# A graph layer whose gathers wait for another engine's work: the wait moved to a later matmul of a step seven behind

## The edit

Each step gets a mark: one matmul of the picks of step h, the last piece that is at least three pieces before the step's last and does not end a round, raises a new semaphore. The gathers of group v wait for the mark of step v - 7, where they waited for the transposes of group v - 12. Ahead of the loop the gathers of the fifth, sixth, seventh and eighth slot wait for the 5th, 12th, 19th and 25th bank of node terms, and the slots after it for the 25th.

```diff
+    EARLY, BANKS_A_SLOT = 4, 7
...
+    PIECES_IN = {}
+    for piece in range(PICKS * NP):
+        PIECES_IN.setdefault(spot(piece), []).append(piece)
+
+    def ends_round(piece):
+        r, c = PIECES[piece % NP]
+        return (r, c + 1) not in PIECES
+
+    NEAR_END, BEHIND = 3, 7
+    MARK_AT = {}
+    for g, of_step in PIECES_IN.items():
+        able = [piece for piece in of_step if not ends_round(piece)]
+        if able:
+            MARK_AT[g] = ([piece for piece in able if piece <= of_step[-1] - NEAR_END] or able)[-1]
+    MARKED = set(MARK_AT.values())
+
+    def marks(g):
+        return sum(h <= g for h in MARK_AT)
...
             for g in range(S):
+                if g >= EARLY:
+                    pool.wait_ge(s_node, min(len(BANKS), (g - EARLY) * BANKS_A_SLOT + 5))
                 fill(0, g, tiles_of(g))
...
                 def refill(k, v, tiles):
 
-                    pool.wait_ge(s_in_T, done(k, v - S))
+                    pool.wait_ge(s_mark, marks(v - BEHIND))
                     pool.nop(nofuse=True)
                     fill(k, v, tiles)
 
                 for g in range(S, FULL):
                     refill(0, g, tiles_of(g))
-                pool.wait_ge(s_in_T, FULL - S + 1)
+                pool.wait_ge(s_mark, marks(FULL - BEHIND))
...
                 if done_with:
                     last.then_inc(s_round, 1)
+                elif n * NP + piece in MARKED:
+                    last.then_inc(s_mark, 1)
```

More of the change, by code:

```diff
@@ L131, in picked @@
         return g in PICK_OF
+    PIECES_IN = {}
[13 more added lines that the diff above has]
+        return sum(h <= g for h in MARK_AT)
+    assert BEHIND < S - 2 and marks(S - BEHIND) > 0
     def tiles_of(g):
@@ L291, in gnn_layer @@
         s_round = sem("round_done")
+        s_mark = sem("pieces_near_end")
         s_picked = sem("rows_picked")
```

## The program it belongs to

```python
m_in = concat([x[src], x[dst], edge_attr])            # 400000 x (64 + 64 + 16)
h = silu(m_in @ W1 + b1)
messages = silu(h @ W2 + b2)
agg = segment_sum(messages, dst, num_segments=12500)
node = silu(concat([x, agg]) @ W3 + b3)
out = layernorm(x + node)
```

## Where the time went without the edit

| | us |
|---|---|
| time, median of 3 runs (3504.11 to 3506.12) | 3505.51 |
| the profiled execution, its time / its span | 3505.19 / 3503.3 |
| TensorE busy in the span (95%) | 3339.3 |
| VectorE busy (80%) | 2787.8 |
| GpSimd busy (75%) | 2626.1 |
| ScalarE busy (30%) | 1059.2 |

### Its profile

One profiled execution on the slowest core, in us unless ns is written; L12 is line 12 of the kernel. 1 busy time (PEld: TensorE's weight loads), 2 busy tenths in 40 slices (PEclk: granted clock), 3 DMA queues, 4 the chain that ended last, 5 costly groups with the idle time before them and its releaser, 6 DMA issues. The chain is left out here.

```text
span 3503.3 us, 55765 instructions
## 1 busy us (share of the span) xinstructions
PE 3339.3 (95%) x19180; PEld 2573.2 (73%) x19180; DVE 2787.8 (80%) x4834; ACT 1059.2 (30%) x1714; POOL 2626.1 (75%) x2785
## 2 busy tenths in 40 slices
PE   4999999999999999999999999999999999999996
PEld 3777777777777777777777777777777777777775
DVE  5788888888888788877778787788877888777786
ACT  3322233322323232232322323223232322323223
POOL 7777777777777777777777777777777777777775
PEclk9999999999999999999999999999999999999998
DMA  7112121221212122122121212112121221221111
GB/s 178 36 36 47 36 42 35 44 40 35 49 35 42 35 42 42 35 42 42 38 40 35 46 38 42 35 36 49 35 42 35 42 42 36 42 42 38 39 29 30
DMA packets 323693, 149.52 MB, mean 43 GB/s; under 512 B 213054, under 2 KB 278623, under 8 KB 323414
## 3 DMA queue, kind: packets, MB, share of 16 engines
q0 software_dynamic: 88800, 91.11, 13.7%
q1 hardware_dynamic: 232774, 54.48, 7.3%
q10 hardware_dynamic: 1840, 0.34, 0.1%
HBM read 136.09 MB, written 9.62 MB: 42 GB/s over the span
## 5 line engine op out<-in xcount | busy, mean ns | idle before, releaser
L519 POOL DMA_INDIRECT edge_in<-in_x_dram,src_i x2775 | 2624.9, 946 | 847.5 <-issue 819.2
L1117 PE MATMUL pick_ps<-parts,rows_T 128*128 128x512 f32 (+1 forms) x9100 | 2141.1, 389 | 21.8 <-DVE kept L880 11.7
L1117 PEld LDWEIGHTS pick_ps<-parts,rows_T 128*128 128x128 f32 x9100 | 1627.8, 188 | 387.7 <-issue 19.0
L618 ACT ACTIVATE z_ps<-z_ps,zero_col 128x512 f32<-128x512 f32 x391 | 258.9, 662 | 2206.8 <-DVE z_ps L811 2206.8
L811 DVE TENSOR_TENSOR z_ps<-z_ps,b_rep 128x512 f32<-128x512 f32 x391 | 273.3, 699 | 542.4 <-PE z_ps L1078 542.2
L1055 PEld LDWEIGHTS in_ps<-ident,edge_in 128*128 128x128 f32 x3128 | 337.9, 141 | 406.3 <-issue 310.7
L1055 PE MATMUL in_ps<-ident,edge_in 128*128 128x128 f32 x3128 | 426.5, 280 | 80.7 <-DMA edge_in<-in_x_dram,src_i 52.4
L610 ACT COPY in_T<-in_ps 128x1024 f32<-128x1024 f32 x391 | 396.2, 1013 | 154.1 <-PE in_ps L1055 151.9
L1078 PEld LDWEIGHTS z_ps<-w_bd,h_T 128*128 128x128 f32 x3128 | 409.5, 192 | 42.2 <-DVE pair L834 11.0
L1078 PE MATMUL z_ps<-w_bd,h_T 128*128 128x128 f32 x3128 | 417.5, 277 | 8.9 <-DVE pair L834 8.9
L1072 PE MATMUL z_ps<-in_T,w_in 128*64 128x512 f32 x782 | 407.9, 603 | 1.2 <-ACT in_T L610 1.2
(11 more groups left out here) (104 smaller groups left out, 1120.6 us busy)
## 6 DMA issues: line engine op xcount, KB each, us to landing
edge_in<-in_x_dram,src_i POOLq DMA_INDIRECT x2775
ea<-in_edge_attr_dram SPq DMA_DIRECT2D x48, 512.0 KB, 4.5
w_in<-node_terms SPq DMA_DIRECT2D x391, 12.0 KB
node_terms<-h_T SPq DMA_DIRECT2D x12, 256.0 KB
node_terms<-lot_T SPq DMA_DIRECT2D x12, 256.0 KB, 2.4
y<-in_x_dram SPq DMA_DIRECT2D x15, 192.0 KB, 3.0
term<-node_terms SPq DMA_DIRECT2D x15, 192.0 KB, 3.2
out_dram<-y SPq DMA_DIRECT2D x15, 192.0 KB
```

What stands on the lines that cost most here:

```text
L519: pool.indirect_dma_start(out=edge_in[:, to_slot, t, XS], out_offset=None, in_=x[:, :], in_offset=bass.IndirectOffsetOnAxis(ap=indices[:, ...
L1117: last = nc.tensor.matmul(pick_ps[at % PICK_BANKS][:, 0:(b - a) * H], rows_T[:, n % ROW_SETS, c, :], parts[:, j, a:b, :].rearrange("p k f ...
```

## On the chip

About level: a run takes 0.16% more time than it did.

| | before | after |
|---|---|---|
| time, median (40 runs each) | 3505.62 us | 3510.92 us |
| ratio, 95% interval | | 1.0016 (1.0011 to 1.002) |
| span of the profiled execution | 3503.3 us | 3509.2 us |
| GpSimd busy | 2626.1 us | 2627.1 us |
| TensorE busy | 3339.3 us | 3341.7 us |

The account below looks back on a forecast made before the run. The prediction took the queue of gathers on GpSimd to bound the kernel. Waits of 4.3 us before group 12 and 0.2 us before group 13 add 4.5 us: 3505.5 becomes 3510.0 us, range 3507.0 to 3513.0.

Parts of the forecast that it names:

- the queue of gathers bounds the kernel: GpSimd's gathers run without a break: 2624.9 us of work and 847.5 us of idle, mostly fixed 0.30 us gaps, make 3472.4 us.
- a stand-still is added whole: Time for which the gather queue on GpSimd stands still is added to the kernel's end.
- group 12 would be the one to wait: First new wait in the loop: group 12, beginning at 123.20 before, would begin at 127.5, 4.3 us lost.
- group 13 by very little: Group 13 waits for the ninth piece of step 6, 136.1 plus 0.3 wake-up against its turn at 136.2: 0.2 us more.
- the queue then falls behind the marks: After group 13, a TensorE step takes 8.43 us and seven gathers 8.73, so the queue waits no more.
- The sum, 4.5 us: Waits of groups 12 and 13 together: 4.3 + 0.2 = 4.5 us, taking 3505.5 to 3510.0 us.
- the mis-sized term: Wake-up from the marked matmul of step 5 to group 12's first gather, put at 0.3 us, like a gap between gathers.
- the forecast 127.5: Start of group 12's gathers: eighth of twelve pieces of step 5 at 127.2, with the 0.3 wake-up 127.5.
- the waits ahead of the loop are free: Ahead of the loop hardly anything waits: 0.2 us at the seventh slot, which only shorten the next wait.
- The danger named: TensorE comes to step 5 some 3 us later, group 12 waits 7.3 us: 3513 us; slower by over 0.2% had chance 0.13.
- Cheaper gathers: Only cheaper gathers on GpSimd could take time away; faster by over 0.2% had chance 0.05.

## Review

### Why the prediction was right

The main cause of the 5.3 us is one wait. GpSimd issues 2775 gathers (each an indirect DMA for one tile of 128 edges) back to back, one each 1.25 us, until 29 us before the end of the kernel. With the change it stands still for 5.05 us before the gathers of group 12, and 0.16 us before those of group 13, until TensorE has done the matmuls of steps 5 and 6 that raise the new semaphore (the marks); together 5.2 us. Nothing makes up for it, since TensorE runs out of gathered rows later on: it waits for none between 200 and 1000 us and for 9.2 us between 1000 and 1400 us, and its busy time in 400 us falls from 396.8 to 385.4 us. This was shown by runs: with the waits for marks at groups 12 and 13 alone the kernel lost 6.7 us (ratio 1.0018, 1.0009 to 1.0028). With the old waits for groups 12 to 35 and the new ones everywhere else it lost nothing that can be told from zero (0.9999, 0.999 to 1.0008). With marks one step later the gap was 14.9 us and the loss 14.5 us; with marks one step earlier there was no gap and no loss that can be told from zero (1.0003, 0.9994 to 1.0012).

Point by point:

- That the queue of gathers bounds the kernel, and a stand-still is added whole, was right. The page hides it: GpSimd is 75% busy and TensorE 95%. But the 847.5 us of idle before gathers were 0.30 us each, and busy and idle together covered the kernel up to its last 30 us. The Trainium skill ("Perfetto Trace Analysis", section "Identifying the Most-Contended Engine") names the engine of highest occupancy as the one to look at, and takes occupancy as a fair measure for GpSimd. Here the measurement decides otherwise: VectorE is busier, with 80%, and in six traces no gather began less than 0.30 us after the end of the one before it, so that the gap after every 0.94 us has to be counted with the gather.
- That group 12 would be the one to wait, and group 13 by very little, was right; so was that the queue then falls behind the marks. Seven gathers take 8.75 us and a step of TensorE 8.44 us.
- The sum, 4.5 us, was a little small, and the mis-sized term is the way from the matmuls to the gather. The mark was put at 8/12 of the step's picks, and 0.3 us were reckoned from there to the first gather; 1.02 us were measured (122.78 + 8/12 x 5.58 = 126.50, and the gather at 127.52). The semaphore record of the trace splits them: the mark was raised at 126.76, 0.26 us later than an even share of the step gives, and the gather began 0.76 us after it. TensorE and the queue both came to this point 0.7 us earlier than in the profile before, which left the distance between them as it was. So the stand-still was 5.05 us and not 4.3; that the gather still began at the forecast 127.5 was luck.
- That the waits ahead of the loop are free was near enough. They held the queue for nothing with the change, and for 0.8 to 1.3 us in the three other kernels that have them; in front of the wait of group 12 such a delay only shortens that wait. Without it a delay should be added to the time, but one of 1.3 us is too small for these runs to show.
- The danger named, TensorE reaching step 5 some 3 us later, did not come: it came 0.7 us earlier. It was not empty: in the profiles of the four other kernels with marks TensorE came to step 5 between 123.22 and 124.94 us, and from 0.2 to 2.3 us behind the queue, where 0.3 us were forecast and found. Cheaper gathers did not come: 946 ns each, before and after.
- The wait of TensorE for gathered rows, 52.4 us before and 58.2 us after, looks like a cause, but goes with the gap: with the two waits alone it was 61.4 us, with the gap of 14.9 us 71.0 us, and 54.5 and 48.7 us in the two kernels without the gap.

### What to carry to other kernels

Add the fixed gap between short instructions to their busy time before calling an engine free: GpSimd, at 75%, never had a longer gap than the usual one before the change, and what it was made to wait ended up in the time. A new wait costs only where its signal comes later than the old turn, so compare the two timelines at the first few iterations, where a queue that runs ahead has its lead. There the signal of eight, seven or six steps back meant a loss too small to tell, 5.3 us or 14.5 us here.

### What the runs showed of the hardware

- Two forms of a wait let go at different speeds here. By the semaphore records of the traces, a gather of the loop began 0.76 us after its mark was raised, each of the six times that a mark held it, in four kernels (126.76 to 127.52 us with the change). Ahead of the loop a gather began 0.26 us after its bank's last matmul raised the semaphore, in three kernels (75.34 to 75.60 us with marks eight steps behind). Ahead of the loop the trace has the wait on the gather itself. In the loop the wait is an instruction of its own, with an empty instruction behind it; that wait ended 0.04 us after the mark (126.80), so the rest passed between it and the gather. Which of the two instructions costs the time was not tried.
- The Trainium skill ("Perfetto Trace Analysis", section "Summary: the profiler window per engine type") says that the end which the profiler shows for TensorE is an estimate. For the marked matmul of step 5 the trace agrees with it closely: the shown end is 126.75 us, the semaphore's record 126.76, and GpSimd's wait on it starts to execute at 126.79.
- A gather takes 0.94 us of GpSimd and 0.30 us until the next one can begin, and its rows land about 2.5 us after the issue. The Trainium skill ("Perfetto Trace Analysis", section "DMA Instruction — SWDGE (GPSIMD)") says that the shown end is that of writing the descriptors and not of the transfer; the trace agrees, with 0.94 us beside 2.5 us.
- The mean gather differs between executions by up to 0.3% (945 ns in two of the profiled executions, 946 in two, 948 in two). Over 2775 gathers this is 6.6 us of busy time, as large as the effect. The two with 948 ns (the two waits alone, and marks six steps behind) took 4.8 and 6.9 us longer than the medians of their kernels. So the single profiled execution tells the gap, and only the medians tell the time.
